# An adaLN block on one core: modulation rows made on four partitions, and a new order of work for the last groups of tokens

## What was changed

The modulation rows (columns 2D to 6D of `wmod`) are now made once as a 4 x 512 block: `setup_compact` multiplies the silu columns with `wmod`, which gives one batch per partition. VectorE copies the block out of PSUM and makes sign, magnitude, gate and the 1 added to the scale on these four partitions. Then one matmul per batch with a one-hot matrix `sel` (made by GpSimd with a memset and a select) spreads a row over 128 partitions, and VectorE copies each into `mod_bc`. The copy `silu_bc` goes. In the part where the last two groups are interleaved with slots, three orders change. On ScalarE the scale rows of group 6 come right behind gelu(3), the tanh of group 7 ahead of slot 5's copy, and the scale rows of group 7 right behind gelu(4). On VectorE the score of group 7, the end of slot 2 and the bias add of slot 3 come ahead of the ranking of group 7, and the end of slot 5 comes earlier within the table. On GpSimd the store of slot 2 stands between the scatters of group 6 and those of group 7.

```diff
--- before.py
+++ after.py
@@ -90,7 +90,7 @@
         cT = sb("cT", [P, B])
         ecT = sb("ecT", [P, B])
         siluT = sb("siluT", [P, B])
-        silu_bc = sb("silu_bc", [P, B, P])
+        sel = sb("sel", [B, B, P])
         modT = sb("modT", [P, 2, NG])
         mod_bc = sb("mod_bc", [P, B, 4, D])
         wred_sb = sb("wred_sb", [P, GD])
@@ -155,8 +155,9 @@
         pos = sb("pos", [P, RECS, TG], I32)
         lg_sb = sb("lg_sb", [P, TG, E])
         rec = sb("rec", [P, RECS, TG * R])
-        signs = rec[:, 2, 0:2 * B * D].rearrange("p (b j d) -> p b j d", b=B, j=2)
-        mags = rec[:, 1, 0:2 * B * D].rearrange("p (b j d) -> p b j d", b=B, j=2)
+        mod_rows = rec[0:B, 0, 0:4 * D].rearrange("b (j d) -> b j d", j=4)
+        signs = rec[0:B, 2, 0:2 * D].rearrange("b (j d) -> b j d", j=2)
+        mags = rec[0:B, 1, 0:2 * D].rearrange("b (j d) -> b j d", j=2)
 
         def rec_of(g):
 
@@ -247,7 +248,7 @@
         c_pool = sem("c_pool"); c_tri = sem("c_tri"); c_dve = sem("c_dve"); c_exp = sem("c_exp"); set_silu = sem("set_silu")
         p_mix = sem("p_mix"); p_cols = sem("p_cols"); p_wv = sem("p_wv"); p_rows = sem("p_rows"); p_turn = sem("p_turn"); p_gate = sem("p_gate")
         set_khi = sem("set_khi"); set_mix = sem("set_mix"); set_cols = sem("set_cols"); set_wv = sem("set_wv"); set_rows = sem("set_rows")
-        set_mod = sem("set_mod"); c_mod = sem("c_mod"); set_turn = sem("set_turn"); set_gate = sem("set_gate"); set_wg = sem("set_wg")
+        c_sel = sem("c_sel"); c_mod = sem("c_mod"); set_turn = sem("set_turn"); set_gate = sem("set_gate"); set_wg = sem("set_wg")
         set_perm = sem("set_perm"); c_wg = sem("c_wg"); c_wgr = sem("c_wgr"); set_wog = sem("set_wog"); set_bout = sem("set_bout")
         s_x = sem("s_x"); s_a = sem("s_a"); s_av = sem("s_av"); s_y = sem("s_y"); s_xt = sem("s_xt")
         s_v = sem("s_v"); s_h2t = sem("s_h2t"); s_lg = sem("s_lg"); s_rk = sem("s_rk")
@@ -335,6 +336,7 @@
             g_.memset(ones_b[:, :], 1.0).then_inc(c_pool, 1)
             g_.memset(blk_mask[:, :, :], 1.0).then_inc(c_pool, 1)
             g_.memset(neg_half[:, :], -0.5)
+            g_.memset(sel[:, :, :], 0.0).then_inc(c_sel, 1)
             g_.memset(tri[:, :, :], 1.0).then_inc(c_tri, 1)
             g_.memset(enda[:, 0:1], 0.0)
             g_.memset(done[:, E:E + 1], 0.0)
@@ -391,10 +393,13 @@
 
             pool.wait_ge(s_ln1, 3)
             rsqrt(ln1_rs[:, :], ln1_ve[:, :], s_rs1)
+            pool.wait_ge(c_sel, 1)
+            g_.affine_select(out=sel[:, :, :], in_=sel[:, :, :], compare_op=ALU.not_equal, fill=1.0,
+                             base=0, pattern=[[-1, B], [0, P]], channel_multiplier=1).then_inc(c_sel, 1)
 
             def setup_rows():
 
-                pool.wait_ge(set_mod, 1)
+                pool.wait_ge(set_rows, B)
                 pool.wait_ge(set_turn, 1)
                 g_.tensor_tensor(wo_g[:, :, :], woT[:, :].unsqueeze(1).broadcast_to([P, B, P]), mod_bc[:, :, 0, :],
                                  ALU.mult).then_inc(set_wog, 1)
@@ -542,11 +547,15 @@
             build_ids(NG - 2)
             build_ids(NG - 1)
             put_early(1)
-            for g in (NG - 2, NG - 1):
-                for t in range(TG):
-                    scatter(g, [t])
-                    apart()
-            for s in range(2, EARLY):
+            for t in range(TG):
+                scatter(NG - 2, [t])
+                apart()
+            put_early(2)
+            apart()
+            for t in range(TG):
+                scatter(NG - 1, [t])
+                apart()
+            for s in range(3, EARLY):
                 put_early(s)
                 apart()
             with pool.Fori(EARLY, WHOLE - RING + 1, RING) as s:
@@ -705,16 +714,16 @@
             keep_h2T(NG - 1)
             gate_exp(NG - 2)
             gelu(3, 1)
+            build_scale(NG - 2)
             keep_logits(NG - 1)
             take_early(6)
+            gate_exp(NG - 1)
             keep_in(5, 5)
-            build_scale(NG - 2)
             gelu(4, 0)
-            gate_exp(NG - 1)
+            build_scale(NG - 1)
             take_early(7)
             keep_in(6, 6)
             gelu(5, 1)
-            build_scale(NG - 1)
             take_early(8)
             for s in range(RING + 1, EARLY):
                 if s + 2 < EARLY:
@@ -777,10 +786,15 @@
             def setup_rows(b):
 
                 if b == 0:
-                    pe.wait_ge(set_silu, 2)
+                    pe.wait_ge(c_sel, 2)
+                    pe.wait_ge(c_mod, 4)
                 if b > 1:
                     pe.wait_ge(set_rows, b - 1)
-                mm(row_ps[b], silu_bc[:, b, :], wmod_sb[:, 2 * D:6 * D], start=True, stop=True).then_inc(p_rows, 1)
+                mm(row_ps[b], sel[:, b, :], mod_rows.rearrange("b j d -> b (j d)"), start=True, stop=True).then_inc(p_rows, 1)
+
+            def setup_compact():
+
+                mm(ps[0:B, 7, :], siluT[:, :], wmod_sb[:, 2 * D:6 * D], start=True, stop=True).then_inc(p_rows, 1)
 
             def setup_turns():
 
@@ -943,8 +957,15 @@
                     if h >= 2:
                         scores(g, h - 2)
                     if isinstance(g, int) and g == 0:
-                        if h < B:
-                            setup_rows(h)
+                        if h == 0:
+                            setup_compact()
+                        if h == 2:
+                            setup_rows(0)
+                        if h == 3:
+                            setup_rows(1)
+                            setup_rows(2)
+                        if h == 4:
+                            setup_rows(3)
                         if h == 5:
                             setup_turns()
                         if h == 7:
@@ -1105,15 +1126,13 @@
             split_mix(1, 1).then_inc(set_mix, 1)
             dve.wait_ge(p_wv, 1)
             v.tensor_copy(wvT[:, :], ps[:, 4, 0:P]).then_inc(set_wv, 1)
-            dve.wait_ge(set_silu, 1)
-            v.tensor_copy(silu_bc[:, :, :], siluT[:, :].unsqueeze(2).broadcast_to([P, B, P])).then_inc(set_silu, 1)
             v.tensor_copy(carry[:, :], region0[:, :]).then_inc(s_cr, 1)
             v.tensor_copy(vbd[:, :, :, :, HD:VW].rearrange("p t h c o -> p (t h) (c o)"),
                           blk_mask[:, :, 0].unsqueeze(1).broadcast_to([P, TG * H, NC])).then_inc(c_dve, 1)
 
             def setup_rows(b):
 
-                dve.wait_ge(p_rows, b + 1)
+                dve.wait_ge(p_rows, b + 2)
                 v.tensor_copy(mod_bc[:, b, :, :].rearrange("p j d -> p (j d)"), row_ps[b]).then_inc(set_rows, 1)
 
             def setup_norms():
@@ -1131,27 +1150,23 @@
                 dve.wait_ge(c_wgr, 1)
                 v.tensor_scalar(wg_u[:, :], wg_sb[:, :], wg_n[:, 2:3], None, ALU.mult).then_inc(set_wg, 1)
 
-            rows = mod_bc[:, :, 0:4:3, :]
+            gates = mod_rows[:, 0:4:3, :]
 
             def setup_mod_a():
 
-                dve.wait_ge(set_rows, B)
-                v.tensor_scalar(signs[:, :, :, :], rows, 0.0, 2.0, ALU.is_ge, ALU.mult)
-                for j in range(2):
-                    last = v.scalar_tensor_tensor(out=mags[:, :, j, :], in0=rows[:, :, j, :], scalar=-1.0, in1=rows[:, :, j, :],
-                                                  op0=ALU.mult, op1=ALU.max)
-                last.then_inc(c_mod, 1)
+                dve.wait_ge(p_rows, 1)
+                v.tensor_copy(mod_rows.rearrange("b j d -> b (j d)"), ps[0:B, 7, :]).then_inc(c_mod, 1)
 
             def setup_mod_b():
 
-                v.tensor_scalar(mod_bc[:, :, 2, :], mod_bc[:, :, 2, :], 1.0, None, ALU.add)
                 dve.wait_ge(c_mod, 1)
-                v.tensor_scalar(mags[:, :, :, :], mags[:, :, :, :], 0.25, None, ALU.max).then_inc(c_mod, 1)
+                v.tensor_scalar(signs, gates, 0.0, 2.0, ALU.is_ge, ALU.mult)
+                v.scalar_tensor_tensor(out=mags, in0=gates, scalar=-1.0, in1=gates, op0=ALU.mult, op1=ALU.max).then_inc(c_mod, 1)
+                v.tensor_scalar(mod_rows[:, 2, :], mod_rows[:, 2, :], 1.0, None, ALU.add)
                 dve.wait_ge(c_mod, 2)
-                for j in range(2):
-                    last = v.scalar_tensor_tensor(out=rows[:, :, j, :], in0=signs[:, :, j, :], scalar=-1.0, in1=mags[:, :, j, :],
-                                                  op0=ALU.add, op1=ALU.mult)
-                last.then_inc(set_mod, 1)
+                v.tensor_scalar(mags, mags, 0.25, None, ALU.max).then_inc(c_mod, 1)
+                dve.wait_ge(c_mod, 3)
+                v.scalar_tensor_tensor(out=gates, in0=signs, scalar=-1.0, in1=mags, op0=ALU.add, op1=ALU.mult).then_inc(c_mod, 1)
 
             def setup_turns():
                 dve.wait_ge(p_turn, 1)
@@ -1377,17 +1392,21 @@
                 for h in range(H):
                     features(g, h)
                     if isinstance(g, int) and g == 0:
-                        if h < B:
-                            setup_rows(h)
+                        if h == 0:
```

(19 more changed lines are left out.)

## The computation

```python
mod = (silu(c) @ wmod).reshape(4, 6, 1, 128)           # c: (4, 128), one row per batch
sa, ca, ga, sb, cb, gb = (mod[:, j] for j in range(6))
ga = (2 * (ga >= 0) - 1) * maximum(abs(ga), 0.25)
gb = (2 * (gb >= 0) - 1) * maximum(abs(gb), 0.25)
h = layernorm(x) * (1 + ca) + sa                       # x: (4, 1024, 128)
x = x + ga * attention(h)                              # 8 heads, features elu(.)+1, blocks of 32 tokens, w_out, b_out
h = layernorm(x) * (1 + cb) + sb
x = x + gb * ffn(h)
# ffn: 8 experts, the top one of each token (first of equals):
#   logits = (h @ w_red) @ normalised(wg).T ; idx = argmax ; score = softmax(logits)[idx]
#   out = (gelu(h @ w1[idx] + b1[idx]) @ w2[idx] + b2[idx]) * score
```

## The kernel as it stood

| | before |
|---|---|
| median of 3 runs | 298.79 us (298.64 to 300.15) |
| the profiled execution, its own time | 300.18 us |
| its span | 298.3 us |
| mean granted TensorE clock | 0.969 of full speed |
| busy TensorE matmul / VectorE / ScalarE / GpSimd | 269.4 / 237.0 / 224.4 / 169.7 us |
| chain that ended last, by engine | TensorE 45%, VectorE 25%, issue 9%, ScalarE 6% |
| granted clock, 205 to 229 us / 229 to 252 us | 0.79 / 1.00 |

### Its profile

One profiled execution on the slowest core, in us unless ns is written; L12 is line 12 of the kernel. 1 busy time (PEld: TensorE's weight loads), 2 busy tenths in 40 slices (PEclk: granted clock), 3 DMA queues, 4 the chain that ended last, 5 costly groups with the idle time before them and its releaser, 6 DMA issues.

```text
span 298.3 us, 11505 instructions
## 1 busy us (share of the span) xinstructions
PE 269.4 (90%) x4012; PEld 219.1 (73%) x4013; DVE 237.0 (79%) x772; ACT 224.4 (75%) x516; POOL 169.7 (57%) x197
## 2 busy tenths in 40 slices
PE   8999699999999999999999998787798899999970
PEld 2666577777777777777777776686698799999970
DVE  3797969889999989989989989996676477666750
ACT  2688688999989899889889888563876476676740
POOL 7004244353484693793793772586499997545551
PEclk9999999999999999999999999797789999999996
DMA  6999600000011010010010031413164545444400
GB/s 156 290 353 309 158 5 0 4 2 4 2 42 41 32 54 30 29 55 30 29 55 31 29 107 51 116 55 126 44 194 127 171 116 130 122 134 117 127 30 0
DMA packets 16239, 26.15 MB, mean 88 GB/s; under 512 B 2607, under 2 KB 11059, under 8 KB 16192
## 3 DMA queue, kind: packets, MB, share of 16 engines
q1 hardware_dynamic: 12896, 17.10, 20.9%
q0 software_dynamic: 3296, 8.41, 7.8%
HBM read 15.32 MB, written 10.64 MB: 87 GB/s over the span
## 4 chain that ended last, share of the span: by engine, by line
PE 45%; DVE 25%; issue 9%; ACT 6%; POOL 1%; DMA 1%; DVEq 1%; POOLq 0%; ACTq 0%; SPq 0%
PE ps L914 9%; DVE phi L1172 9%; PE ps L886 9%; PE ps L809 6%; PE ps L811 4%; PE ps L810 4%; PE ps L820 4%; PE ps L834 2%; DVE h L1241 2%; PE ps L842 2%; PE ps L863 2%; ACT ebuf L575 2%; ACT ebuf L579 2%; DVE ln_st L1224 2%; DVE vbd L1180 1%
## 5 line engine op out<-in xcount | busy, mean ns | idle before, releaser
L1172 DVE SCALAR_TENSOR_TENSOR phi<-ps,ebuf 128x512 f32<-128x512 f32 x128 | 81.9, 680 | 13.3 <-ACT ebuf L579 13.3
L575 ACT ACTIVATE ebuf<-ps 128x1024 f32<-128x1024 f32 x64 | 65.6, 1024 | 16.1 <-PE ps L811 15.4
L579 ACT ACTIVATE ebuf<-ebuf 128x512 f32<-128x512 f32 x128 | 74.4, 636 | 0.1
L809 PE MATMUL ps<-hT_hi,mix_lo 128*128 128x512 f32 x128 | 58.5, 457 | 7.9 <-DVE phi L1172 5.8
L633 ACT ACTIVATE gT<-ps,b_cols 128x128 f32<-128x128 f32 x156 | 44.5, 368 | 17.2 <-PE ps L886 13.3
L811 PE MATMUL ps<-hT_hi,mix_hi 128*128 128x512 f32 x128 | 50.6, 396 | 0.0
L810 PE MATMUL ps<-hT_lo,mix_hi 128*128 128x512 f32 x128 | 50.6, 395 | 0.0
L914 PE MATMUL ps<-w_sb,gT 128*128 x312 | 44.7, 289 | 5.1 <-DVE y L1491 3.4
L914 PEld LDWEIGHTS ps<-w_sb,gT 128*128 128x128 f32 x312 | 40.3, 202 | 6.9 <-issue 6.8
L458 POOL DMA_INDIRECT sorted_rows<-rec,pos x32 | 32.6, 1020 | 12.4 <-issue 10.5
L527 POOL DMA_INDIRECT out<-yo,tok x27 | 27.2, 1006 | 20.2 <-DVE yo L1507 17.6
(11 more groups left out here) (210 smaller groups left out, 478.2 us busy)
## 6 DMA issues: line engine op xcount, KB each, us to landing
rin<-sorted_rows SPq DMA_DIRECT2D x39, 192.5 KB, 2.6
w1b<-in_L_ffn_w SPq DMA_DIRECT2D x1, 2048.0 KB, 14.2
sorted_rows<-pad_rec SPq DMA_DIRECT2D x9, 192.5 KB, 5.9
w1b<-in_L_ffn_b SPq DMA_DIRECT2D x1, 512.0 KB, 6.4
sorted_rows<-rec,pos POOLq DMA_INDIRECT x32, 3.2
out<-yo,tok POOLq DMA_INDIRECT x27
wmod_sb<-in_L_wmod SPq DMA_DIRECT2D x1, 384.0 KB, 3.9
x_all<-in_L_attn_x SPq DMA_DIRECT2D x1, 256.0 KB, 3.0
```

The costliest lines, as they stand in the source:

```text
L575: nc.scalar.activation(ebuf[:, h % 2, :, :], x_ps[h % 2], ACT.Relu, scale=-1.0).then_inc(s_neg, 1)
L579: nc.scalar.activation(ebuf[:, h % 2, j, :], ebuf[:, h % 2, j, :], ACT.Exp, scale=-1.0).then_inc(s_exp, 1)
L809: mm(x_ps[h % 2][:, j, :], mix_lo[:, j, h, :], hi, start=True, stop=False)
L1172: v.scalar_tensor_tensor(out=phi[:, h % 4, j, :], in0=x_ps[h % 2][:, j, :], scalar=0.0, in1=ebuf[:, h % 2, j, :], op0=ALU.max, op1=ALU.add ...
```

## Timing with the edit

New time over old: 1.0161, so slower.

The changed kernel takes 307.04 us (median of 10 executions, 301.81 to 309.84); the kernel before, timed beside it, takes 300.10 us (298.62 to 300.96). It is slower. The ratio of the two is 1.0161 with an interval of 1.0096 to 1.0226. That ratio leaves out the executions that lie more than 1.5% above the fastest, and here those are more than half, so the median of all, 2.3% above before, is larger. The time of an execution goes with its mean granted clock: 301.81 us at 0.965, 305.96 at 0.952, 307.11 at 0.945, 309.84 at 0.940. The profiled execution is one of the common ones (307.64 us, clock 0.945).

What follows compares the result with a forecast made beforehand. It took VectorE to pace the first group from about 27 to 38 us, and TensorE's wait for a bias add to count most in the tail: 298.8 - 1.4 - 2.0 = 295.4 us, between 293.2 and 297.8 us.

Steps and rivals of the forecast that it cites:

- VectorE's passes shrink from 3.9 us to 1.2 us, with 0.7 us for a copy: First group: four gate passes, 3.9 us on 128 partitions, estimated at 1.2 us on four, plus 0.7 us copying rows from PSUM.
- of the 2.0 us net, 1.4 us reach the end, since VectorE sets the pace of the first group: First group, VectorE gapless from 27 to 38 us: 1.4 of 2.0 us saved reach the end, as ScalarE becomes the limit.
- passes in head 1 can push back the small chain through GpSimd to the norms wg_n: Head 1: earlier gate passes can push back the small chain that ends in the 1.60 us wait for wg_n.
- TensorE's granted clock: Reordered tail: clock stays low for longer, named within the strongest way to a slower kernel; no size of its own.
- the interleaved part saves 2.0 us, mostly the outer product's wait for a bias add: Tail: slot 4's outer product loses nearly all its 2.16 us wait for slot 3's bias add; 2.0 us saved.
- The way to the other side: Head 1 passes and paired row matmuls cancel the saving, tail clock stays low: 300.5 us; slower by over 0.5% had chance 0.06.

## Afterwards

### Why the prediction was wrong

**What made the kernel slower.** The kernel took 307.04 us in place of 300.10 us. The modulation rows on four partitions cost 9.7 us (307.04 us with the whole change, 297.32 us with the new order of the interleaved part alone; 8.9 us with each taken against the kernel before that was timed beside it). About 7.6 of the 9.85 us that group 2 is late come from TensorE's clock, which stays at half from about 23 to 40 us; the other 2.2 us are waits, as the kernel with the spreading moved one head later shows, whose clock stays full and whose group 2 is 2.21 us late. Two things together go with the long drop. TensorE stands idle for 2.72 us ahead of the first spreading matmul, which needs gates that VectorE is still making; and the spreading matmuls have only four rows of weights. With full matmuls and the same idle time the drop lasted 3.4 us and the kernel took 300.07 us. With the idle time filled and the narrow matmuls kept it lasted 6.8 us and the kernel took 302.61 us. With both it lasted 17.1 us, though TensorE was busy in every microsecond of it. These lengths are of one trace each; the executions bear out the first comparison, as all ten with full matmuls ran at a mean clock of 0.961 or more and nine of the changed kernel's ten at 0.952 or less.

**Step: VectorE's passes shrink from 3.9 us to 1.2 us, with 0.7 us for a copy.** Right: 1.36 us (0.27, 0.41, 0.27, 0.41) and 0.67 us. The add of 1 to the scale takes another 0.21 us where it took 0.41 us.

**Step: of the 2.0 us net, 1.4 us reach the end, since VectorE sets the pace of the first group.** This is the step that failed. VectorE had no gap from 27 to 38 us, but the new passes don't stand there; they stand in head 1, and in front of a matmul that TensorE must issue in order. Before, the row matmuls had operands ready since 13.2 us and never waited, and the gates were made behind them. Now compact product, copy, gates, spreading and copies are one chain, and the next head's matmuls are queued behind it. VectorE was given less work and was then left waiting, with idle times of 2.40 and 3.06 us ahead of the features of heads 3 and 4. With the spreading one head later and the clock full, group 2 was still 2.21 us late and the kernel took 2.75 us more than with the interleaved part alone: even without a drop of the clock this term is a loss of 2 to 3 us and not a gain of 1.4 us.

**Step: passes in head 1 can push back the small chain through GpSimd to the norms wg_n.** They did, by little: the norms were ready at 27.97 us in place of 26.68 us. The product that uses them came at 29.69 us in place of 26.71 us, but by then it waited no more for the norms; it stood behind the copies of two spread rows, which in turn waited for the row matmuls. The prediction named the paired row matmuls too, but weighed both at nothing in its sum.

**Step: TensorE's granted clock.** It was named, as a risk of the reordered tail. There, between 180 and 290 us, it was at half for 10.2 us in place of 13.6 us before. The drop that decided came in the setup, 17.1 us at half; it is the larger part of the miss, and the prediction had no term for it. The Trainium skill has, in "TensorE: Matmul & The Clock Gate", section "What's actually happening", that "the default state is throttled, and activity releases the throttle". The trace agrees in part: the clock was at half from 23 us on, behind the 2.72 us of idle. But a busy engine did not bring it back, since TensorE was busy for 16.00 of 16 us between 24 and 40 us with the clock at 0.50 all along. The same page, in "Part 3: Packing small matmuls — row/col tiling", says that most of the array sits idle when the weights have fewer than 128 rows or columns. No run measures the array's use itself; the runs show only that making these matmuls full cut the drop from 17.1 to 3.4 us.

**Step: the interleaved part saves 2.0 us, mostly the outer product's wait for a bias add.** Right in size as far as four executions tell: 2.0 us with this part alone (299.29 to 297.32 us), where the interval allows 0.9 to 5.6 us. The wait of 2.16 us is gone, and GpSimd's wait for the scale rows fell from 6.21 to 1.84 us, so they come 4.4 us earlier, as forecast. How the 2.0 us divide among the moved pieces was not tried.

**The way to the other side** was told with its right first half, that the passes in head 1 and the row matmuls delay the first heads, but as a loss that only cancels the gain. Its second half, a clock that stays low for longer in the reordered tail, didn't come. Its 300.5 us lie near the 300.07 us of the kernel with the spreading later, which lost nothing to the clock in the setup; since the loss there was 2 to 3 us by waits and the tail was no slower, the nearness is in part luck.

**What stays open.** Each kernel has one trace, and the drop differs from one execution to the next: the changed kernel's fastest ran at a mean clock of 0.965, close to the 0.9695 that the four executions with the interleaved part alone have on average, and took 301.81 us. A wait of 2.54 us among full matmuls brought no drop in the kernel before, and one of 2.74 us among full matmuls brought a short one. Whether the length, the place or chance makes that difference isn't settled. The four-row matmuls without a wait, two and two, brought no drop in the one trace, while with the idle time filled the clock fell behind three of them; that isn't settled either. The filling matmuls were bf16 and the others of that stretch fp32, and whether they count alike for the clock was not tried.

### What to carry to other kernels

Making an intermediate narrow so that VectorE's passes get short helps only if nothing in program order waits for the new, longer chain: look at which engine's queue the consumer stands in, and put it behind work that is ready. Spread such a product with full matmuls; one with four rows of weights took as long (1.09 us) as one with 128 (1.10 us), and with the full ones the time at half clock was 13.7 us shorter. When a change puts a wait or narrow matmuls on TensorE, price the clock first: here each microsecond at half made the next groups 0.45 us late (an estimate from five traces), and 17 of them outweighed everything that the change could save.

### What the runs showed of the hardware

- TensorE's granted clock fell to half and stayed there for 17.1 us while the engine was busy without a break; with full matmuls in the same places it was back after 3.4 us.
- The clock also fell with TensorE never idle, behind three matmuls with four rows of weights among wider ones (a drop of 6.8 us). An idle time of 2.54 us in the kernel before brought none, one of 2.74 us among full matmuls brought a drop of 3.4 us.
- VectorE's passes took the same time on four and on 128 partitions: 0.41 and 0.42 us for 256 elements each.
